# Attention on Trainium2: adding the masks of both score orders in one run of four 32-row matmuls

**Profile.** The page is one execution under the profiler, slowest core; times in us unless marked ns, Lnnn a source line. Parts: engine busy times, 40 slices in busy tenths (PEclk is TensorE's granted clock), DMA queues, the critical chain, the costliest instruction groups (busy, mean ns, idle before and its releaser), DMA issues. The chain is left out here.

```text
span 639.7 us, 17897 instructions
## 1 busy us (share of the span) xinstructions
PE 578.3 (90%) x6280; PEld 482.1 (75%) x6280; DVE 480.6 (75%) x1174; ACT 279.9 (44%) x548; POOL 205.7 (32%) x256
## 2 busy tenths in 40 slices
PE   5769998999999856998999999788999999999994
PEld 5647876777787645787788877576888888888884
DVE  2858878977988758686787788675887887887863
ACT  2356645645755423564575564353233233233220
POOL 4233214314412574324445547732021021020122
PEclk9969999999999976998999999899999999999998
DMA  7123122112111363445445645000010000110000
GB/s 223 61 68 86 40 66 66 36 63 66 53 55 40 106 190 105 132 138 148 140 131 149 166 117 168 13 5 34 1 34 2 33 33 0 33 33 0 18 18 16
DMA packets 43086, 46.13 MB, mean 72 GB/s; under 512 B 5056, under 2 KB 31328, under 8 KB 43024
## 3 DMA queue, kind: packets, MB, share of 16 engines
q1 hardware_dynamic: 41104, 42.57, 22.8%
q0 software_dynamic: 704, 1.92, 1.0%
q10 hardware_dynamic: 1216, 0.79, 0.5%
HBM read 32.48 MB, written 10.94 MB: 68 GB/s over the span
## 5 line engine op out<-in xcount | busy, mean ns | idle before, releaser
L1957 PE MATMUL bank<-xT_hl_c,w_up 128*128 128x512 f32 x432 | 118.1, 409 | 2.4 <-ACTq L67 2.4
L141 POOL TENSOR_TENSOR rstd<-mv,norm_c 128x4 f32<-128x4 f32 x24 | 5.2, 216 | 292.4 <-DVE mv L135 189.1
L1282 DVE TENSOR_REDUCE nmax<-bank 128x4 f32<-128x512 f32 x112 | 72.0, 685 | 22.9 <-PE bank L1439 21.5
L1879 ACT ACTIVATE sg<-bank 128x512 f32<-128x512 f32 x72 | 43.0, 597 | 105.0 <-PE bank L1957 103.1
L1186 ACT ACTIVATE prob<-bank 128x512 f32<-128x512 f32 x128 | 69.4, 594 | 42.9 <-PE bank L1439 36.5
L1957 PEld LDWEIGHTS bank<-xT_hl_c,w_up 128*128 128x128 f32 x432 | 76.1, 189 | 15.8 <-ACTq L67 2.6
L1973 PEld LDWEIGHTS bank<-w_down,hid 128*128 128x128 f32 x576 | 74.4, 191 | 6.0 <-issue 0.5
L1973 PE MATMUL bank<-w_down,hid 128*128 128x128 f32 x576 | 75.6, 275 | 0.0
L1429 PE MATMUL bank<-neg_i,mask 64*128 64x256 bf16 x512 | 51.5, 280 | 9.6 <-issue 3.2
L1912 DVE TENSOR_TENSOR gu<-sg,bank 128x512 f32<-128x512 f32 x64 | 43.8, 685 | 21.4 <-PE bank L1957 11.4
L1916 DVE TENSOR_TENSOR hid<-gu,bank 128x512 f32<-128x512 f32 x64 | 44.0, 687 | 6.5
(11 more groups left out here) (220 smaller groups left out, 1192.3 us busy)
## 6 DMA issues: line engine op xcount, KB each, us to landing
rows<-sum_rows_scratch SPq DMA_DIRECT2D x32, 256.0 KB, 3.2
k_stack<-k_scratch SPq DMA_DIRECT2D x32, 128.0 KB, 2.8
q_stack<-q_scratch SPq DMA_DIRECT2D x32, 128.0 KB, 2.8
k_scratch<-k_part SPq DMA_DIRECT2D x16, 192.0 KB, 2.3
q_scratch<-q_part SPq DMA_DIRECT2D x16, 192.0 KB, 2.4
x<-xT_in SPq DMA_DIRECT2D x8, 256.0 KB, 8.2
mask<-mask_in SPq DMA_DIRECT2D x8, 256.0 KB, 3.0
xres<-x_in SPq DMA_DIRECT2D x8, 256.0 KB, 3.7
```

The lines of the kernel that those rows point to most:

```text
L1282: dve.tensor_reduce(nmax[:, b, 4 * u:4 * u + 4], (SS0, SS1)[n % 2][:, :].rearrange("p (i k) -> p i k", i=4), AX_X, ALU.max, negate=True).t ...
L1879: act.activation(sg[:, k, :], GG[k][:, :], ACT.Silu).then_inc(a_s.sem, 1)
L1957: mm = pe.matmul(bank[:, :], w_up[:, which, a, c, :], xT_hl[par][:, v, :], start=(n == 0), stop=(n == 2))
```

**Old kernel.**

| what | value |
|---|---|
| median time of the kernel, 3 runs | 638.13 us |
| all three times | 638.27, 638.13, 637.15 us |
| span of the profiled execution, first to last instruction | 639.7 us |
| granted TensorE clock, mean of the span | 0.967 of full speed |
| TensorE matmuls busy, whole span | 578.3 us (90%) |
| VectorE busy, whole span | 480.6 us (75%) |
| ScalarE busy, whole span | 279.9 us (44%) |
| attention, 330 to 390 us: TensorE busy | 58.96 of 60 us, clock 1.00 |
| attention, 330 to 390 us: VectorE busy | 47.55 of 60 us |
| mask matmuls of 64 x 256 (L1429), all | 512 of them, 51.5 us busy |
| row maxima of VectorE (L1282) | 112, 685 ns each, 22.9 us idle just before them |

**Task.**

```python
scores = jnp.einsum('bhqd,bhkd->bhqk', q, k) / jnp.sqrt(jnp.float32(HD))
scores = jnp.where(mask, jnp.float32(-1000000000000000.0), scores)
attn = jax.nn.softmax(scores, axis=-1)
ctx = jnp.einsum('bhqk,bhkd->bhqd', attn, v)
```

**Change tried.** The 128 rows of the mask are split in four quarters of 32 rows and no longer in two halves of 64. Each quarter of the rows writes a bank of its own: quarters 0 and 1 write TT0 and TT1, quarters 2 and 3 write SS0 and SS1. A matmul now covers 32 tokens of a score row and four heads (128 columns) where it covered 64 tokens (256 columns). Four versions of the mask, each rotated by another 32 tokens, bring each part of the mask to each quarter, and the four versions are run one after the other: 16 matmuls for the four banks, where there were 4 for TT and 4 for SS. The masks of SS are now written before the products of TT, and so the wait for the maxima of VectorE stands ahead of the whole call and no longer between the two score orders. The host lays the mask out anew in the same size.

```diff
--- before.py
+++ after.py
@@ -1419,15 +1419,14 @@
             def stacked(g, par, half):
                 pe.wait_ge(d_k[half].sem[par], d_k[half].at(g, par))
                 pe.wait_ge(d_q[half].sem[par], d_q[half].at(g, par))
-                pe.wait_ge(g_mask.sem, g_mask.at(g, 2 * half + 1))
-
-            def masked(banks, par, b, kind):
-
-                for ver in range(2):
-                    for j in range(2):
-                        rows, half = slice(64 * j, 64 * j + 64), (j + ver) % 2
-                        pe.matmul(banks[j][:, :].rearrange("p (i h k) -> p i h k", i=4, h=2)[:, :, half, :],
-                                  mask[rows, par, b, kind + ver, :], bc(neg_i[rows, None, 64 * j:64 * j + 64], [64, 4, 64]),
+
+            def masked(places, b):
+
+                for ver in range(KINDS):
+                    for j, bank, par in places:
+                        rows, part = slice(32 * j, 32 * j + 32), (j + ver) % 4
+                        pe.matmul(bank[:, :].rearrange("p (i h k) -> p i h k", i=4, h=4)[:, :, part, :],
+                                  mask[rows, par, b, ver, :], bc(neg_i[rows, None, 32 * j:32 * j + 32], [32, 4, 32]),
                                   start=(ver == 0), stop=False, skip_group_check=True)
 
             def products(banks, left_stack, right_stack, k, par, b, p, done):
@@ -1441,27 +1440,23 @@
                         if i == 3:
                             mm.then_inc(done.sem, 1)
 
-            def scores(g, par, b, p):
-
-                pe.wait_ge(v_max.sem, v_max.at(g, 4 * b + 2 * p - 1))
-                masked((SS0, SS1), par, b, 2)
-                products((SS0, SS1), q_stack, k_stack, NROW, par, b, p, p_s)
-
-            def scoresT(g, par, b, p):
-
+            def both(g, par, b, left, p):
+
+                if left and b % 2 == 0 and p == 0:
+                    pe.wait_ge(g_mask.sem, g_mask.at(g + 1, b + 1))
                 pe.wait_ge(a_exp.sem, a_exp.at(g, 4 * b + 2 * p - 1))
-                masked((TT0, TT1), par, b, 0)
-                products((TT0, TT1), k_stack, q_stack, NROW + 3, par, b, p, p_t)
-
-            def both(g, par, b, left, p):
-
+                places = [(0, TT0, par), (1, TT1, par)]
+                if left:
+                    pe.wait_ge(v_max.sem, v_max.at(g + 1, 4 * b + 2 * p - 1))
+                    places += [(2, SS0, 1 - par), (3, SS1, 1 - par)]
+                masked(places, b)
                 if p == 0:
                     pe.wait_ge(d_m[b // 2].sem[par], d_m[b // 2].at(g, par))
-                scoresT(g, par, b, p)
+                products((TT0, TT1), k_stack, q_stack, NROW + 3, par, b, p, p_t)
                 if left:
                     if b % 2 == 0 and p == 0:
                         stacked(g + 1, 1 - par, b // 2)
-                    scores(g + 1, 1 - par, b, p)
+                    products((SS0, SS1), q_stack, k_stack, NROW, 1 - par, b, p, p_s)
 
             def weigh(g, par, b, k):
 
@@ -1561,19 +1556,21 @@
                 if b == 0 and p == 1:
                     pe.wait_ge(v_q.sem, v_q.at(1, 0))
                 pe.wait_ge(v_max.sem, v_max.at(0, 4 * b + 2 * p - 3))
-                masked(banks, 0, b, 2)
+                masked([(2, banks[0], 0), (3, banks[1], 0)], b)
                 products(banks, q_stack, k_stack, NROW, 0, b, p, p_s)
 
             project_v(0, 0, PF)
             project_v(1, 1, U0)
             stacked(0, 0, 0)
             pe.wait_ge(g_init, 2)
+            pe.wait_ge(g_mask.sem, g_mask.at(0, 1))
             for b in range(2):
                 for p in range(2):
                     first_scores(b, p)
             mixer_output(pe, t, NG - 1, PO)
             max_rows(0, 0, (t["x1_res"].sem, t["x1_res"].at(NG - 1, 0)))
             stacked(0, 0, 1)
+            pe.wait_ge(g_mask.sem, g_mask.at(0, 3))
             for b in range(2, GS):
                 for p in range(2):
                     first_scores(b, p)
@@ -2038,7 +2035,9 @@
     a["xT"] = a["xT"].reshape(-1, P).T
     a["ctxT"] = a["ctxT"].reshape(-1, P).T
     m = np.asarray(a["mask"]).reshape(NSEQ, P, P)
-    kinds = (m, np.roll(m, P // 2, 1), m.swapaxes(1, 2), np.roll(m.swapaxes(1, 2), P // 2, 1))
+    half = P // 2
+    turned = [np.roll(m, -32 * v, 1)[:, :half] for v in range(KINDS)], [np.roll(m.swapaxes(1, 2), -32 * v, 1)[:, half:] for v in range(KINDS)]
+    kinds = [np.concatenate(two, 1) for two in zip(*turned)]
     a["mask"] = np.ascontiguousarray(np.stack(kinds).transpose(2, 1, 0, 3)).reshape(P, NSEQ * KINDS * P).view(np.int32)
     for k in ("Wq", "bq", "Wk", "bk"):
         a[k] = a[k].reshape(-1, XH, XD).swapaxes(-1, -2).reshape(a[k].shape)
```

**After the run.** Change in run time: +1.5%.

The changed kernel took 648.07 us (median of 4 runs, 645.32 to 649.77), the kernel before 638.2 us in the same comparison (637.15 to 639.15). The ratio is 1.0147, with a 95% interval of 1.0121 to 1.0173: slower by 9.9 us.

A forecast was written before the change was run, and what follows sets the result against it. The loop through VectorE, 2.26 us against 2.01, was to set the pace for about five of a group's eight calls, the others saving 0.15 us each: about 0.5 us more per group, 3.5 over seven groups, 641.6 us, range 635 to 650.

The forecast's parts named there:

- upper end: Attention calls: if the quarters overlap less than fully, call and loop both grow, up to 10 us in all.
- The cause of the loss: Attention calls: the wait for VectorE's maxima moves ahead of the whole call, making a loop of 2.26 us against 2.01.
- The length of the loop: Close attention calls: maxima, hand-over, masks with tile change and products to the first maximum take together 2.26 us.
- the 0.5 us forecast: Each group of eight attention calls: about 0.5 us more per group, 3.5 us over seven groups.
- VectorE's slack: About five close calls of a group: each loses 0.25 us, less where VectorE had slack.
- The tile change: Inside an attention call: the array's change from 32-row to 64-row tiles costs an estimated 0.05 to 0.1 us.
- Four quarters at once: Mask run: if four quarters truly run at once, 16 matmuls of 128 columns take the old run's 0.22 us.
- the 0.15 forecast for the saving: TensorE in an attention call: one mask run less saves about 0.15 us, 8 us of work over 56 calls.
- The way to the other side: Between attention calls: other matmuls shift, VectorE's wait is hidden, full 8 us saved; chance of over 0.2% faster 0.22.

**Why the prediction was right in its direction and too small in size.**

The prediction was 641.6 us with a range of 635 to 650; measured were 648.07 us, and a loss of 9.9 us where 3.5 were forecast. That the range held the measured time is luck: its upper end was for quarters that overlap less than fully, and they overlapped fully.

**The cause of the loss: right.** It said that the wait for VectorE's maxima, moved ahead of the whole call, closes a loop longer than TensorE's own work. With only that wait moved, and every matmul as before, the kernel took 646.96 us against 637.72 beside it: 9.2 of the 9.9 us. With VectorE's maxima taken over half the keys, the kernel before took 639.97 us and the changed one 638.97, and the difference was gone. The early wait for the maxima is the main cause: calls that stood 2.0 us apart stood 2.43 us apart.

**The length of the loop: mis-sized, and this is the step that failed.** The loop was summed up as maxima 1.29, hand-over from VectorE to TensorE 0.06, masks with the tile change 0.27, products of the transposed scores (TT) 0.22, products of the plain scores (SS) to the first maximum 0.42: 2.26 us. The calls stood 2.43 us apart. Two terms were too small. Masks with the tile change took 0.33 to 0.34 us (346.78 to 347.11, 349.26 to 349.60). The hand-over took 0.15 us: the maxima ended at 350.25 + 1.29 = 351.54, and the masks started at 351.69. The 0.06 us had been read where the array stood ready in a run of 64-row work; in the changed kernel another tile shape comes before the masks. That the shape is what makes the hand-over longer is not shown: with the wait alone moved, the 64-row masks also follow another shape and start 0.06 to 0.10 us after the maxima (348.96 + 1.29 to 350.31, 346.49 + 1.29 to 347.88). TensorE waited for the maxima 35 times, on average five times in each of seven groups, so the 0.17 us that was missing is 0.85 us a group; with the 0.5 us forecast that gives about 1.35 us a group, and 1.33 were measured.

That the two agree so well is in part luck. The terms of the prediction, five calls a group that lose 0.25 us and three that save 0.15, give 0.8 us a group and not 0.5; the rest was taken off as VectorE's slack, with no row for it. Some slack was there: of two calls that stood 2.23 us apart (354.04 to 356.27) the distance grew by 0.20 us only, to 2.43 (356.96 to 359.39).

**The tile change: foreseen, and over the top of its estimate.** It was put at 0.05 to 0.1 us, from no row of the kernel before, and the loop used 0.05. It is 0.11 us a change: with the masks in 32-row quarters but in two runs a call, a run of 64-row products between 32-row masks took 0.33 us for 0.22, and the kernel 653.68 us. The prediction also left out the 16 calls that make one order of scores only: they save no run, and each pays about 0.1 us for the change (a mask run of 0.33 us for 0.23 in the last group). The Trainium skill, page TensorEngine Tiling (Array Packing), section Key Properties, says that changing the tiling mode drains the engine; the trace agrees that a change costs time, these 0.11 us.

**Four quarters at once: right.** The prediction assumed that the four quarters of the mask run at the same time. 16 matmuls of 128 columns and one shape change took 0.34 us, no more than one old mask run of 0.22 and the change of 0.11. A call fell from 1.00 to 0.88 us; the 0.15 forecast for the saving was 0.03 too high.

**The way to the other side, about 630 us, did not come.** It needed VectorE's wait to be hidden. Even with the maxima halved, when TensorE no longer stood idle for them in the close calls, the changed kernel came to 638.97 us. There it waited 7.8 us in all for the stacks of q and k, which a DMA brings, so the saved 0.12 us a call, 6.7 us over 56 calls, can go back to a transfer. How much of it did is open.

**What to carry to other kernels.**

When two pieces of work are merged, their waits merge too: the merged piece starts with the later of them. Before such a merge, add up the loop of every buffer it overwrites (read, hand-over, rewrite, hand-over) and set it against the time between two rewrites; here that was 2.43 us against 2.0. Take the hand-over and the first run from rows in which the same change of shape stands, and where there is none, leave room for it: 0.17 us in a loop that ran 35 times is 6.0 us, nearly all of the 6.4 by which the forecast fell short. Within a merged piece, put first what feeds the longest loop, but not where it must wait for a transfer that the other work could cover.

**What the runs showed of the hardware.**

A change between 32-row and 64-row tiles cost 0.11 us at a granted clock of 1.00, in both directions: where 32-row masks and 64-row products alternated, three runs with such a change behind them took 0.33 us each, against 0.22 us without a change. A run of 64-row products with 128-row work behind it took 0.32 us in the kernel before, which points to about 0.1 us for that change as well. The 16 weight loads of a mask run in the changed kernel took 0.23 us in all at 94 ns each, so several of them load at once. The mask run takes 0.34 us, about 0.23 without its change of shape, so whether the loads or the matmuls bound it is open.

The order of two equal runs of products was worth several microseconds through a transfer that arrived in between: the changed kernel with the products of SS first in all calls took 648.39 us, and with the two calls of each group that wait for the stacks of q and k left out of the swap 644.4 us. The intervals of their ratios to the kernel before, 1.0107 to 1.0195 and 1.0058 to 1.0132, still touch.
